# Search and projection work of an attention layer rearranged: stack layout in DRAM, moments in three tasks, mask of two groups on TensorE

**Trace summary.** The page is one execution under the profiler, slowest core; times in us unless marked ns, Lnnn a source line. Parts: engine busy times, 40 slices in busy tenths (PEclk is TensorE's granted clock), DMA queues, the critical chain, the costliest instruction groups (busy, mean ns, idle before and its releaser), DMA issues. The chain is left out here.

```text
span 1887.9 us, 72246 instructions
## 1 busy us (share of the span) xinstructions
PE 1774.8 (94%) x29972; PEld 862.4 (46%) x29972; DVE 1601.9 (85%) x4124; ACT 1398.3 (74%) x2997; POOL 637.3 (34%) x1237
## 2 busy tenths in 40 slices
PE   7899999999899999999989999999989999999961
PEld 3334445555344444445444444445534454445421
DVE  4799888889899898889889898989989999999532
ACT  4347877777778788777777787877778777888861
POOL 5412213122335343331334262522232333311454
PEclk9989999999999999999999999999999999999975
DMA  7661413333243342415143351513233251401120
GB/s 228 184 138 63 132 57 89 98 90 101 62 111 113 86 137 70 148 59 122 40 105 101 106 153 41 131 68 98 84 87 86 62 114 39 130 15 38 44 86 29
DMA packets 168310, 176.72 MB, mean 94 GB/s; under 512 B 26992, under 2 KB 135024, under 8 KB 167984
## 3 DMA queue, kind: packets, MB, share of 16 engines
q1 hardware_dynamic: 166888, 171.42, 32.1%
q10 hardware_dynamic: 1096, 0.69, 0.1%
HBM read 103.61 MB, written 68.42 MB: 91 GB/s over the span
## 5 line engine op out<-in xcount | busy, mean ns | idle before, releaser
L950 ACT ACTIVATE probs<-banks 128x512 f32<-128x512 f32 (+3 forms) x2560 | 1194.6, 543 | 345.0 <-PE banks L796 338.2
L1021 DVE TENSOR_REDUCE max_part<-banks 128x1 f32<-128x512 f32 x1536 | 1001.6, 683 | 70.0 <-PE banks L796 64.2
L796 PE MATMUL banks<-q_stack,k_stack 99*32 99x512 bf16 (+3 forms) x10240 | 883.1, 350 | 12.2 <-ACT probs L950 7.0
L796 PE MATMUL banks<-k_stack,q_stack 96*32 96x512 bf16 (+3 forms) x10240 | 880.2, 352 | 9.8 <-DVE max_part L1021 3.6
L904 PE MATMUL banks<-probs,v_group 128*32 128x512 f32 (+3 forms) x5120 | 591.9, 532 | 26.8 <-POOL probs L690 26.1
L1024 DVE CUSTOM_DVE_ANT_0 masked_tile<-banks,causal 128x128 f32<-128x128 f32 (+3 forms) x1024 | 480.8, 483 | 44.3 <-PE banks L796 39.1
L796 PEld LDWEIGHTS banks<-q_stack,k_stack 99*32 99x32 bf16 x10240 | 298.7, 96 | 386.5 <-ACT probs L950 196.3
L796 PEld LDWEIGHTS banks<-k_stack,q_stack 96*32 96x32 bf16 x10240 | 301.7, 97 | 346.1 <-issue 131.9
L690 POOL TENSOR_SCALAR_AFFINE_SELECT probs<-probs 128x512 f32<-128x512 f32 x256 | 162.9, 638 | 723.3 <-ACT probs L950 692.4
L904 PEld LDWEIGHTS banks<-probs,v_group 128*32 128x32 f32 x5120 | 157.3, 110 | 107.8 <-POOL probs L690 38.8
L796 PE MATMUL banks<-xT,wT 128*32 128x512 f32 x1024 | 135.3, 618 | 0.4 <-ACT xT L962 0.4
(11 more groups left out here) (90 smaller groups left out, 829.8 us busy)
## 6 DMA issues: line engine op xcount, KB each, us to landing
q_stack<-q_parts SPq DMA_DIRECT2D x384, 64.0 KB, 3.0
k_stack<-k_parts SPq DMA_DIRECT2D x384, 64.0 KB, 3.1
v_scratch<-v_pad SPq DMA_DIRECT2D x32, 512.0 KB, 3.6
v_group<-v_scratch SPq DMA_DIRECT2D x64, 256.0 KB, 4.5
y_scratch<-o_sb SPq DMA_DIRECT2D x64, 256.0 KB, 4.3
q_parts<-parts SPq DMA_DIRECT2D x32, 384.0 KB, 3.0
k_parts<-parts SPq DMA_DIRECT2D x32, 384.0 KB, 3.5
x_in<-in_L_attn_x SPq DMA_DIRECT2D x18, 512.0 KB, 4.7
```

What stands on the lines that cost most here:

```text
L796: last = nc.tensor.matmul(out[lo:hi], left[:, lo:hi], right, **flags)
L950: nc.scalar.activation(probs[:, s % PSLOTS, h, 0:w], st_ps[t % PS_RING][:, 0:w], ACT.Exp, scale=SCALE).then_inc(exps_done, 1)
L1021: last = nc.vector.reduce_max(slot, ps, AX_X)
```

**Starting point.**

| | before |
|---|---|
| median of 3 runs (lowest to highest) | 1886.75 us (1885.84 to 1887.5) |
| the profiled execution | 1889.7 us, span 1887.9 us |
| busy: TensorE, VectorE, ScalarE, GpSimd | 94%, 85%, 74%, 34% |
| mean granted TensorE clock | 0.97 |
| TensorE busy in 0 to 160 us | 142.5 us |
| TensorE busy in 160 to 1750 us | 1556.2 us |
| TensorE busy in 1750 to 1888 us | 76.0 us |
| DMA queues, share of 16 engines' span | q1 32.1% |

**Computes.**

```python
B, T, C, H = 4, 2048, 256, 16
q, k, v = heads(x @ Wq.T + bq), heads(x @ Wk.T + bk), heads(x @ Wv.T + bv)
att = einsum('bhqd,bhkd->bhqk', q, k) / sqrt(C)
att = softmax(where(tril, att, -inf))
x = layernorm(x + (att @ v) @ Wo.T + bo)
x_scale = max(amax(abs(x), -1), 1e-6) / 127
x_q = clip(round(x / x_scale), -128, 127)          # int8
x = layernorm(x + (x_q @ weight_q.T) * x_scale * weight_scale + bias)
```

**Patch.** In DRAM the parts of q and k now lie by group, part, dimension and head instead of by channel; the columns of Wq and Wk and their biases are permuted to match. A stack is loaded by six transfers instead of twelve, and the parts are stored by two instead of one. The moments of both norms are three tasks of the GpSimd order instead of one. In blocks 2 to 5 ScalarE instead of VectorE evicts q and k with the bias. In the searches of groups 0 and 1, the causal mask of the diagonal tile is added in PSUM by one more product (identity by a bfloat16 mask), and VectorE takes a plain maximum. The scheduler now counts the issue of a transfer as 430 ns and the second diagonal instruction of VectorE, and it places the projections of blocks 4 to 15 from step 14 at 4.15 steps apart instead of from step 1 at 3.7.

```diff
+RUNS = [(0, 3), (3, 2), (5, 1)]
+ISSUE_NS = 430
-                    dma_free = max(dma_free, now + 1300) + result
+                    dma_free = max(dma_free, now + busy - ISSUE_NS + 1300) + result
-def on_sp(place, dma_ns, task, needs=()):
-    PLAN.add("sp", place, 70, dma_ns, task, needs)
+def on_sp(place, dma_ns, task, needs=(), issues=1):
+    PLAN.add("sp", place, ISSUE_NS * issues, dma_ns, task, needs)
+ACT_EVICTS = (2, 3, 4, 5)
...
-        on_dve(place - 1, 560, ("evict_qk", n, u), needs, ("qk", n, u))
+        if n in ACT_EVICTS:
+            on_act(place - 1, CH, ("evict_qk", n, u), needs, ("qk", n, u), 1)
+        else:
+            on_dve(place - 1, 560, ("evict_qk", n, u), needs, ("qk", n, u))
...
-    on_pool(a["mom1"], 3600, ("mom1", m), [("bn1", m, t) for t in range(TPC)])
+    for part in range(3):
+        on_pool(a["mom1"], 1200, ("mom1", m, part), [("bn1", m, t) for t in range(TPC)] + (
+            [("mom1", m, part - 1)] if part else []))
...
-    plan_projection(n, [NSTEP * G * b + 1 + (8 * j + k) * 3.7 for k in range(8)])
+    plan_projection(n, [NSTEP * G * b + 14 + (8 * j + k) * 4.15 for k in range(8)])
+ADDED_MASK = (0, 1)
-        on_dve(places[t], cols * 1.043 + 65, ("take", g, t), [("sc", g, t)], ("sc", g, t))
+        on_pe(places[t], cols * 0.4167 + 3 + 56 * (diagonal and g in ADDED_MASK), ("sc", g, t), needs, ("sc", g, t))
+        on_dve(places[t], cols * 1.043 + (150 if diagonal and g not in ADDED_MASK else 65), ("take", g, t),
+               [("sc", g, t)], ("sc", g, t))
-        on_sp(place, 3900, ("stacks", g, c), needs)
+        on_sp(place, 2900, ("stacks", g, c), needs, 2 * len(RUNS))
+            if t == 0:
+                needs += [("w", 3), ("w", 4)]
-    qk_parts = [nc.dram_tensor(f"{n}_parts", [B * C, NC, PARTS, CH], BF16).ap() for n in "qk"]
+    qk_parts = [nc.dram_tensor(f"{n}_parts", [GROUPS, NC, PARTS, HD, HG, CH], BF16).ap() for n in "qk"]
...
-                sp.dma_start(qk_parts[u // CC][n // NC * C + (u % CC) * P:n // NC * C + (u % CC + 1) * P, n % NC],
-                             parts[:, u]).then_inc(parts_stored[u], 16)
+                for half in range(2):
+                    g = n // NC * G + 2 * (u % CC) + half
+                    sp.dma_start(qk_parts[u // CC][g, n % NC].rearrange("s d h t -> (d h) s t"),
+                                 parts[half * HG * HD:(half + 1) * HG * HD, u]).then_inc(parts_stored[u], 16)
...
-                for term, pair in enumerate(TERMS):
-                    for stack, scratch, part in zip((q_stack, k_stack), qk_parts, pair):
-                        rows = scratch[g * HG * HD:(g + 1) * HG * HD, c, part].rearrange("(h d) t -> d h t", d=HD)
-                        sp.dma_start(stack[term * HD:(term + 1) * HD, g % 2, c], rows
-                                     ).then_inc(stack_loaded[g % 2][c], 16)
+                for first, terms in RUNS:
+                    rows = slice(first * HD, (first + terms) * HD)
+                    q_rows = qk_parts[0][g, c, TERMS[first][0]].unsqueeze(0).broadcast_to([terms, HD, HG, CH])
+                    sp.dma_start(q_stack[rows, g % 2, c], q_rows).then_inc(stack_loaded[g % 2][c], 16)
+                    sp.dma_start(k_stack[rows, g % 2, c], qk_parts[1][g, c, 0:terms].rearrange("s d h t -> (s d) h t")
+                                 ).then_inc(stack_loaded[g % 2][c], 16)
...
                 for m, b_ in enumerate((bq, bk)):
-                    sp.dma_start(bqk[:, m * CC:(m + 1) * CC],
-                                 b_.rearrange("(o p) -> p o", p=P)).then_inc(biases_loaded, 16)
+                    for k in range(G):
+                        sp.dma_start(bqk[k % 2 * HG * HD:(k % 2 + 1) * HG * HD, m * CC + k // 2],
+                                     b_[k * HG * HD:(k + 1) * HG * HD].rearrange("(h d) -> d h", h=HG)
+                                     ).then_inc(biases_loaded, 16)
...
-            def moments(m, which):
+            def moments(m, which, part):
...
+                if part == 0:
...
+                elif part == 1:
...
+                else:
...
                     cols = CH if kc < c else (i + 1) * P
+                    added = kc == c and a in ADDED_MASK
                     last = product(ps[:, 0:cols], q_stack[:KS, a % 2, c, h, i * P:(i + 1) * P],
-                                   k_stack[:KS, a % 2, kc, h, 0:cols], start=True, stop=True)
+                                   k_stack[:KS, a % 2, kc, h, 0:cols], start=True, stop=not added)
+                    if added:
+                        last = product(ps[:, i * P:cols], ident16[:], causal16[:], start=False, stop=True)
...
+            def evict_qk(n, u):
...
+                nc.scalar.activation(rest[:, slot(u)], ring("qk", n, u), ACT.Identity, bias=bqk[:, u:u + 1]
+                                     ).then_inc(ring_taken[BANK["qk", n, u]], 1)
...
-                if kc < c:
-                    last = nc.vector.reduce_max(slot, ps, AX_X)
+                if kc < c or g in ADDED_MASK:
+                    last = nc.vector.reduce_max(slot, ps if kc < c else ps[:, 0:keys], AX_X)
```

More of the change, by code:

```diff
@@ L230, in plan_projection @@
         on_pool(place + 3, 1160, ("part2", n, u), [("part1", n, u)])
-        on_sp(place + (4 if n >= NC else 1), 1920, ("store_parts", n, u), [("part2", n, u)])
+        on_sp(place + (4 if n >= NC else 1), 1920, ("store_parts", n, u), [("part2", n, u)], 2)
     for w in range(2):
@@ L253, in plan_final @@
     on_sp(a["load"] + 0.1, 2560, ("load_y", m), [("store_y", G * b + k, c) for k in range(G)] +
-          ([("z2", prev, 1)] if prev is not None else []))
+          ([("z2", prev, 1)] if prev is not None else []), 3)
     on_sp(a["load"] + 0.2, 2560, ("load_xb", m), [("z2", prev, 1)] if prev is not None else [])
@@ L257, in plan_final @@
     on_sp(a["inv_out"], 640, ("inv_out", m), [("recip", m)])
-    on_sp(a["inv_in"], 2560, ("inv_in", m), [("inv_out", m)] + ([("cap", prev)] if prev is not None else []))
+    on_sp(a["inv_in"], 2560, ("inv_in", m), [("inv_out", m)] + ([("cap", prev)] if prev is not None else []),
+          3)
     for w in range(2):
@@ L269, in plan_final @@
             on_dve(a["bn1"] + 0.3 * t, 335, ("bn1", m, t), [("add_z", m, w)])
-            on_act(a["xn"] + 0.5 * t, C, ("xn", m, t), [("mom1", m)], None, 2)
+            on_act(a["xn"] + 0.5 * t, C, ("xn", m, t), [("mom1", m, 2)], None, 2)
             on_act(a["scaled"] + 0.5 * t, C, ("scaled", m, t), [("inv", m), ("xn", m, t)], None, 2)
             on_dve(a["bn2"] + 0.3 * t, 335, ("bn2", m, t), [("z2", m, w)])
-            on_act(a["out"] + 0.5 * t, C, ("out", m, t), [("mom2", m)], None, 2)
+            on_act(a["out"] + 0.5 * t, C, ("out", m, t), [("mom2", m, 2)], None, 2)
         on_pool(a["xnb"] + w, 1190, ("xnb", m, w), [("xn", m, 3)])
-    on_pool(a["mom1"], 3600, ("mom1", m), [("bn1", m, t) for t in range(TPC)])
+    for part in range(3):
+        on_pool(a["mom1"], 1200, ("mom1", m, part), [("bn1", m, t) for t in range(TPC)] + (
+            [("mom1", m, part - 1)] if part else []))
     on_dve(a["amax"], 1200, ("amax", m), [("xn", m, t) for t in range(TPC)])
@@ L285, in plan_final @@
         on_pool(a["z2"] + w, 1190, ("z2", m, w), [("scale_ffn", m, w), ("xnb", m, w)])
-    on_pool(a["mom2"], 3600, ("mom2", m), [("bn2", m, t) for t in range(TPC)])
+    for part in range(3):
+        on_pool(a["mom2"], 1200, ("mom2", m, part), [("bn2", m, t) for t in range(TPC)] + (
+            [("mom2", m, part - 1)] if part else []))
     on_sp(a["store"], 2560, ("store", m), [("out", m, t) for t in range(TPC)])
@@ L316 @@
         needs = [("stacks", g, c)] if t == 0 or MAXT[t - 1][0] != c else []
-        on_pe(places[t], cols * 0.4167 + 3, ("sc", g, t), needs, ("sc", g, t))
-        on_dve(places[t], cols * 1.043 + 65, ("take", g, t), [("sc", g, t)], ("sc", g, t))
+        diagonal = kc == c
+        on_pe(places[t], cols * 0.4167 + 3 + 56 * (diagonal and g in ADDED_MASK), ("sc", g, t), needs, ("sc", g, t))
+        on_dve(places[t], cols * 1.043 + (150 if diagonal and g not in ADDED_MASK else 65), ("take", g, t),
+               [("sc", g, t)], ("sc", g, t))
         if t in MAX_END:
@@ L395, in transformer_layer @@
         causal = sb("causal", [P, CH], F32)
+        causal16 = sb("causal16", [P, P], BF16)
         wT = sb("wT", [P, 4, CC, C], F32)
@@ L515, in ring, with by_head, by_dimension @@
             return ring_ps[BANK[entry]]
+        def by_head(row):
+            return row.rearrange("p (x h d) -> p x d h", h=HG, d=HD)
+        def by_dimension(m):
+            return wT[:, m].rearrange("p i (x d h) -> p (i x) d h", h=HG, d=HD)
         def tokens(array, n):
@@ L565, in load_stacks @@
                     for u in (g % G // 2, CC + g % G // 2):
-                        sp.wait_ge(parts_stored[u], 16 * (NC * (g // G) + c + 1))
+                        sp.wait_ge(parts_stored[u], 32 * (NC * (g // G) + c + 1))
                 if g >= 2:
```

(81 more changed lines are left out.)

**Predicted.** The prediction took TensorE to bound the kernel, idle for 113 of 1888 us. Its terms gave 1887 - 15 - 5 - 5 = 1862 us, with a range of 1838 to 1885 us.

**After the run.** The edit cost 1.1% of the run time.

| | before | changed |
|---|---|---|
| median (lowest to highest, runs) | 1887.12 us (1885.84 to 1890.02, 4) | 1908.18 us (1905.38 to 1912.35, 4) |
| ratio | 1 | 1.0111, 95% interval 1.0089 to 1.0133 |
| profiled execution, span | 1889.7 us, 1887.9 us | 1905.4 us, 1903.5 us |
| idle of TensorE in the span | 113.1 us | 115.9 us |

The account below looks back on a forecast made before the run.

Parts of the forecast that it names:

- Half the stack transfers matter for the first stacks alone, as DMA engines are busy only 35% later.: Stack loads: halving the transfers was to matter only for the first stacks, DMA engines later being 35% busy; no gain counted.
- The moments in three tasks, 15 us off.: Products with v wait 26.1 us for GpSimd's masking; with the moments split, masks can slip between: 15 us off.
- The front, 5 us off: First groups: plain maxima save VectorE 11 to 17 us, ScalarE takes 12 us of evictions, added products cost TensorE: net 5 us off.
- Projections further apart, 5 us off.: Steady part: spaced projections and an order counting transfer issue cost leave fewer bursts on VectorE and the ring: 5 us off.
- The added products, 7 to 13 us.: Masks in groups 0 and 1: four narrow matmuls 128 times cost TensorE 7 to 13 us, partly where already busy.
- The strongest way to the other side: Masks still wait behind GpSimd work, added products cost 13 us, later projections delay a stack: about 1900 us; slower given 0.12.

**Why the prediction was wrong.**

The forecast was 1862 us, within 1838 to 1885 us, and faster with a chance of 0.80; the changed kernel took 1908.2 us, a ratio of 1.0111 (1.0089 to 1.0133).

**The main cause.** The stacks are loaded by six merged transfers instead of twelve. With these loads, the new layout and the halved stores alone, the kernel before took 1920.2 us against 1888.6 us (ratio 1.0171). With the layout and the stores kept but a stack loaded by twelve transfers it took 1888.3 us (ratio 0.9998). The changed kernel with the old layout, loads and stores took 1893.5 us against 1888.6 us (ratio 1.0028) and not 1908.2 us. So the merged loads cost 32 us in the old order, and in the new order, where they were only tried together with layout and stores, some 15 of the 21 us.

They do so because some of them don't spread over the DMA engines. In the trace of the changed kernel, a stack took a median of 11.5 us from its first issue to its last landing, against 8.9 us with twelve loads. At the end of one such stack the mean share of the 16 engines was 0.23 for 4 us, as much as fewer than four of them. What else the queue carries landed late: loads of v after 10.3 us instead of 4.5 us. One late landing in group 3 (of the 16 groups of heads, counted from 0), for GpSimd's product with inv (one over the sums of the softmax), held up the moments (the small steps that give mean and spread of a norm) by 5.9 us, these the normalisation on ScalarE by 6.8 us, and that the exponentials and TensorE by 6.6 us. With the old transfers the first two of these waits were 2.6 and 4.1 us. Which waits make up the rest of the 15 us wasn't settled.

The Trainium skill has the rule, in "DMA: Bandwidth & Descriptors", section "Why a DMA increments its semaphore by 16 and not by 1": a transfer uses the largest number of engines up to 16 that divides the size of the outermost dimension (of size above 1) on both sides, and the issuing sequencer adds the missing updates in one go. By that rule, as an estimate, the merged load of three terms of q, whose source begins with a broadcast over 3, uses 3 engines, that of two terms 2 engines, and the other four loads 16 each; that makes 3 + 1 + 2 + 1 + 4 x 16 = 71 updates for a stack, and the trace agrees: it has 71. Their order agrees as well. If the narrow loads lie on the same first engines, 13 engines have only their shares of the four wide loads, which with the two updates of the sequencer makes 13 x 4 + 2 = 54 early updates. The third engine adds 5. The first two engines have 4 updates up to the first wide load of k, and their last 8 come with the two-term load of q and behind it. In the trace a median stack has its 54th update after 5.9 us and its 55th after 6.6 us, the 63rd after 8.5 us, and then, after a gap of 1.7 us, the last 8 from 10.1 to 11.5 us. So the two merged loads of q are the narrow ones and those of k spread. No run merged the loads of q or of k alone. By the same rule padding the pieces changes nothing in the number of engines, and loads of 16 rows use all 16; the traces agree, with 71 updates with padding and 192, 16 for each of twelve, with loads of 16 rows.

The merged loads turned the outcome into a loss, but they are not the whole miss. Without them the changed kernel would still have been 31 us above the forecast (1893.5 us against 1862 us), since none of the 25 us of gains showed in the time.

Step by step:

- **"Half the stack transfers matter for the first stacks alone, as DMA engines are busy only 35% later."** This is the step that failed: it put at nothing a term that cost some 15 us here and 32 us alone. It counted transfers and read a mean over all 16 engines. A mean share of 0.35 says nothing of a transfer that queues behind a backlog on two or three engines, and in the changed kernel that share hardly moved (0.36) while the landing of a load of v took twice as long.
- **The moments in three tasks, 15 us off.** Wrong. With that part alone the kernel before took the same time (ratio 0.9997), with 5.0 us fewer waits for GpSimd and more for ScalarE. In the whole change the wait of the products with v for GpSimd's masking fell further than forecast, from 26.1 us to 5.6 us, but not by the split: it stayed at 5.5 us when the moments were made one task again, and came back to 19.9 us when the projections were placed as before. Nor was anything won, since the wait of the scores for ScalarE rose from 7.0 us to 33.8 us. In the changed kernel the split even costs: with one task it took 1898.2 us (ratio 1.0058). Where these 10 us lie wasn't settled; the split lets tasks that wait for late transfers stand between the parts.
- **The front, 5 us off, by plain maxima instead of masked ones on VectorE and by evictions moved to ScalarE.** The size came out by luck. The changed kernel does reach group 3 at 421.2 us instead of 426.1 us, and at 415.6 us with the old transfers. But the later projections alone bring the kernel before there at 417.1 us, and the changed kernel with its projections placed as before gets there at 431.3 us. So the lead came from the projections, which only moved work into later groups; what is left for mask, evictions and new durations together is 1.5 us (417.1 us to 415.6 us). VectorE was relieved, though less than it might: it is 4.4 us less busy between 160 and 250 us, and the plain maxima of the diagonal tiles took 282, 417, 550 and 684 ns by size, 483 ns on average, just above the 430 to 480 ns that were estimated. TensorE was busy all of that stretch in both kernels.
- **Projections further apart, 5 us off.** Wrong: with them alone the kernel before had a ratio of 1.0019 (1.0000 to 1.0038), and putting them back in the changed kernel did not help (1.0124).
- **The added products, 7 to 13 us.** They are 512 products of 128 columns; by the start distances of the trace 59 ns for each set of four, 7.6 us in all. With the old transfers the changed kernel is 5 us slower than the kernel before (ratio 1.0028, 1.0013 to 1.0042); these products may be that, but they weren't taken away alone.
- **The strongest way to the other side** gave 1900 us by masks that still wait, added products at their full 13 us and a late stack. Late landings were it indeed, but it put them down to the later projections and not to the loads themselves, and TensorE waited only 5.6 us for the masks.

**What to carry to other kernels.**

Fewer transfers are not by themselves cheaper ones: before merging loads, look at the outermost dimension on both sides, above all a broadcast put in front, and after it compare the landing time of transfers that were not touched, since they show the backlog. The mean share of the DMA engines did not show it here. And where each engine runs a fixed order, a wait removed in one place can come back in another: try one part alone, in both kernels, before crediting it with a wait that vanished or with a lead at some point of the run. A lead in the middle may only be work moved behind it.

**What the runs showed of the hardware.**

- Halving the transfers of a stack halved the time to issue them (6.6 us to 3.4 us) and still lengthened first issue to last landing from 8.9 us to 11.5 us, and to 12.7 us in the order of the kernel before.
- Where every load has 16 rows, packets of 4 KB (a mean of 243 ns each) were as good as packets of 1 KB (64 ns): twelve loads of a stack landed after 8.7 us with the one and 8.9 us with the other.
- Beside the backlog the issuing was slower too: the longest issue of a load of v was 2.1 us before, 5.6 us in the changed kernel and 2.2 us in it with the old transfers.
